# A chain of four graph layers: the attention layer as one loop over records, its scatters moved between layers

### What is the reference?

```python
h = relu(layernorm(x)); x = x + L0(h)    # edge network, sum by target, node network
h = relu(layernorm(x)); x = x + L1(h)    # relation layer
h = relu(layernorm(x)); x = x + L2(h)    # attention layer
h = relu(layernorm(x)); x = x + L3(h)    # message layer
...
# L1: w = alpha[type]; both directions of every edge
out = segment_sum(w * (h @ W)[dst], src) + segment_sum(w * (h @ W)[src], dst) + bias
# L2: 8 heads of 32
p = h @ W.T
a = sum(p[src] * a_src) + sum(p[dst] * a_dst) + sum(relu(attr @ We.T + be) * p[dst])   # per head
a = where(a >= 0, a, 0.2 * a)
ex = exp(a - segment_max(a, dst)[dst])
out = segment_sum(p[src] * ex / max(segment_sum(ex, dst)[dst], 1e-10), dst) + bias
# L3: 4 heads, 64 features a message, softmax over the edges of a target
out = segment_sum(messages(h[src]) * norm, dst)
```

### What was edited?

The relation layer adds its result to its own rows in SBUF as before, but writes all 10,000 of them in order to a new DRAM array `xc` with plain transfers, and scatters only the first tile of every group to x; the other three tiles of each group are loaded again from `xc` and scattered in the attention layer. The own rows of the last two groups (1,000 records) are fetched in the relation layer, and the scatters by target are spread over fewer steps. The attention layer is one loop: it gathers from `xc` by position, works with records along the free axis, keeps a running largest score, spreads the exponents of 8 heads over 256 rows by a matrix product, and stores x plus its sums in order to the last third of `xc`. The message layer gathers from `xc`, adds the row and scatters without accumulating.

```diff
 # records: positions in xc
+        dve.tensor_scalar(rc(D_AT_DST), part[:, 1, :], -1.0, None, ALU.add)
+        dve.tensor_scalar(rc(D_AT_SRC), part[:, 2, :], -1.0, None, ALU.add)
...
 # node network, GpSimd
-            per = R.NT * G // C.NT
-            for q in range(C.NT // G):
+            NQ = C.NT // G - C.LATER
+            spread = NQ - 2
+            for q in range(NQ):
...
-                R.put_by_dst(pool, range(q * per, (q + 1) * per))
+                if q < spread:
+                    R.put_by_dst(pool, range(q * R.NT // spread, (q + 1) * R.NT // spread))
...
 # relation layer, SyncE
+            for t in steps:
+                sp.wait_ge(rows_ready, t.g * 2 + 2)
+                sp.dma_start(rows_of(xc, t.g, G, TE), C.x_own[:, t.g * G:(t.g + 1) * G, :]).then_inc(kept, 16)
+            sp.wait_ge(kept, 16 * NG)
 # relation layer, GpSimd
             def store(t):
                 pool.wait_ge(rows_ready, t.g * 2 + 2)
                 pool.sem_inc(passed, 1)
-                for j in range(G):
-                    i = t.g * G + j
-                    pool.indirect_dma_start(out[:, :], IOA(C.put[:, i:i + 1], 0), C.x_own[:, i, :], None,
-                                            bounds_check=N - 1, oob_is_err=False).then_inc(put, 16)
+                i = t.g * G
+                pool.indirect_dma_start(out[:, :], IOA(C.put[:, i:i + 1], 0), C.x_own[:, i, :], None,
+                                        bounds_check=N - 1, oob_is_err=False).then_inc(put, 16)
             for t in steps[0:RB]:
                 fetch(t)
+            for i in range(C.NT - C.LATER * G, C.NT):
+                pool.indirect_dma_start(C.x_own[:, i, :], None, x1_dram[:, :], IOA(C.own[:, i:i + 1], 0),
+                                        bounds_check=N - 1, oob_is_err=False).then_inc(C.own_in, 16)
...
-def attention_scores(nc, K, A, V, out):
+def attention_layer(nc, K, A, V, C, xc, out):
+            def load_spare(t):                                  # SyncE
+                if t >= 1:
+                    sp.wait_ge(spare_put, 16 * SPARE * t)
+                for k in range(2):
+                    at = (2 * t + k) * GE + TE
+                    sp.dma_start(spare[:, k, :, :], xc[at:at + GE - TE, :].rearrange("(j p) d -> p j d", p=TE)) \
+                        .then_inc(spare_in, 16)
...
+            for t in (1, 2):                                    # GpSimd
+                fetch_dst(t)
+                fetch_src(t)
+            for t in range(NG):
+                put_spare(t)
+                if t + 3 < NG:
+                    fetch_src(t + 3)
+                    fetch_dst(t + 3)
...
+            def softmax(t):                                     # VectorE
+                b = t % 2
...
+                dve.scalar_tensor_tensor(out=score[:, :], in0=raw[:, :], scalar=0.2, in1=raw[:, :], op0=ALU.mult,
+                                         op1=ALU.max).then_inc(score_ready, 1)
...
+                dve.tensor_tensor_scan(upto[:, :], fence[:, b, 0:GE], score[:, :], most[:, 1 - b, GE - 1:GE], ALU.add,
+                                       ALU.max).then_inc(upto_ready, 1)
...
+                dve.tensor_tensor_scan(most[:, b, ::-1], fence[:, b, GE:0:-1], upto[:, ::-1], NEG, ALU.add, ALU.max) \
+                   .then_inc(most_ready, 1)
...
+            for t in range(NG + 2):
+                if t >= 2:
+                    add_up(t - 2, 0)
+                if t < NG:
+                    products(t)
+                if t >= 2:
+                    add_up(t - 2, 1)
+                if 1 <= t <= NG:
+                    weigh(t - 1)
+                    shares(t - 1)
+                if t + 2 < NG:
+                    shift(t + 2)
+                if t < NG:
+                    softmax(t)
+                if t + 2 < NG:
+                    norm.scales(dve, t + 2, t % 2)
+                if t < NG:
+                    sums(t)
...
+            def spread(t, c):                                   # TensorE
...
+                pe.matmul(p_src[:, 0:GE + 1], heads_t[:, c * P:(c + 1) * P], ex[:, t % 2, :], start=True, stop=True) \
+                  .then_inc(ex_spread, 1)
...
+            for t in range(NG + 2):
+                if t < NG:
+                    project(t, 0)
+                if t >= 2:
+                    back(t - 2, 1)
+                if t < NG:
+                    project(t, 1)
+                if 1 <= t <= NG:
+                    spread(t - 1, 0)
+                if t + 1 < NG:
+                    turn_attributes(t + 1)
+                    turn(t + 1, 0)
+                if 1 <= t <= NG:
+                    spread(t - 1, 1)
+                    turn_sums(t - 1)
+                if t + 1 < NG:
+                    turn(t + 1, 1)
+                if t < NG:
+                    pe.wait_ge(prod_ready, 2 * t + 2)
...
+                    for c in range(DC):
+                        mm = pe.matmul(p_s[:, 0:GE], heads[:, c, :], prod[:, c, :], start=(c == 0), stop=(c == DC - 1))
+                    mm.then_inc(s_mm, 1)
+                if 1 <= t <= NG:
+                    back(t - 1, 0)
...
-def attention_sums(nc, K, V, name, NHEAD, per_head, guard, out):
+def message_sums(nc, K, V, name, NHEAD, guard, xc, out):
...
                     pool.indirect_dma_start(out[:, :], IOA(idx[:, b, j:j + 1], 0), rows[:, b, j, :], None,
-                                            bounds_check=N - 1, oob_is_err=False,
-                                            compute_op=ALU.add).then_inc(put[b], 16)
+                                            bounds_check=N - 1, oob_is_err=False).then_inc(put[b], 16)
...
+                for c in range(2):
+                    dve.wait_ge(x3_in[b], t.round(2) * 16)
+                    dve.wait_ge(rows_scaled, t.g * 2 + c + 3)
+                    dve.tensor_tensor(rows[:, b, 2 * c:2 * c + 2, :], rows[:, b, 2 * c:2 * c + 2, :],
+                                      x3[:, b, 2 * c:2 * c + 2, :], ALU.add).then_inc(rows_ready, 1)
```

More of the change, by code:

```diff
@@ L356, with __init__ @@
 class Sorted:
-    def __init__(self, nc, ctx, rows):
+    LATER = 2
+    def __init__(self, nc, ctx, ctx_own, rows):
         def sb(name, shape, dt):
@@ L1241, in _, with relation_layer @@
             groups(pe, body)
-def relation_layer(nc, K, A, V, C, rec_d, x1_dram, out):
+def relation_layer(nc, K, A, V, C, rec_d, x1_dram, xc, out):
     N = out.shape[0]
@@ new lines, in attention_layer @@
+        heads_t = sb("heads_t", [NHEAD, D])
+        w_edge = sb("w_edge", [4, D])
+        bias = sb("bias", [TE, D])
+        low = sb("low", [NHEAD, 1])
+        x_src = sb("x_src", [TE, 2, G, D])
+        x_dst = sb("x_dst", [TE, DB, G, D])
+        h = sb("h", [TE, 2, 2 * G, D])
+        h_t = sb("h_t", [P, 2, 2, DC, GE])
+        attr_t = sb("attr_t", [4, 2, GE])
+        enc = sb("enc", [P, DC, GE])
+        prod = sb("prod", [P, DC, GE])
+        proj = sb("proj", [P, 2, DC, GE])
+        fence = sb("fence", [NHEAD, 2, GE + 1])
@@ new lines, in attention_layer @@
+        raw = sb("raw", [NHEAD, GE])
+        score = sb("score", [NHEAD, GE])
+        upto = sb("upto", [NHEAD, GE])
+        most = sb("most", [NHEAD, 2, GE])
+        less = sb("less", [NHEAD, GE + 1])
+        ex = sb("ex", [NHEAD, 2, GE + 1])
+        den = sb("den", [NHEAD, 2, GE])
+        den_old = sb("den_old", [NHEAD, 1])
+        wide = sb("wide", [P, DC, GE + 1])
+        m = sb("m", [P, DC, GE])
+        run = sb("run", [P, 2, DC, GE])
+        run_old = sb("run_old", [P, DC])
+        share = sb("share", [TE, 2, G, NHEAD])
@@ L1495, in attention_scores @@
+        x3 = sb("x3", [TE, 2, G, D])
+        spare = sb("spare", [TE, 2, G - 1, D])
+        p_t = [pb(f"p_t{c}", [P, 512]) for c in range(DC)]
+        p_e = pb("p_e", [P, 512])
+        p_dst = [pb(f"p_dst{c}", [P, 512]) for c in range(DC)]
+        p_src = pb("p_src", [P, 512])
+        p_s = pb("p_s", [NHEAD, 512])
+        p_r = pb("p_r", [TE, 2, D])
+        norm = Norm(nc, ctx, "al", sem, TE, 2 * G, K["eps"])
         w_in = sem("w_in")
-        setup = sem("setup")
+        heads_set = sem("heads_set")
@@ new lines, in attention_layer @@
+        wide_ready = sem("wide_ready")
+        old_ready = sem("old_ready")
+        den_ready = sem("den_ready")
+        den_turned = sem("den_turned")
+        den_held = sem("den_held")
+        share_ready = sem("share_ready")
+        m_ready = sem("m_ready")
+        run_old_ready = sem("run_old_ready")
+        run_ready = sem("run_ready")
+        row_scaled = sem("row_scaled")
+        back_mm = sem("back_mm")
+        x3_ready = sem("x3_ready")
+        x3_out = [sem(f"x3_out{b}") for b in range(2)]
@@ L1518, in attention_scores @@
+        spare_in = sem("spare_in")
+        spare_put = sem("spare_put")
         passed = sem("passed")
         block = ctx.enter_context(nc.Block())
-        def groups(eng, body):
-            over_groups(eng, NG, 2, 4, body)
-        first = [Step(0, b, 2, NG) for b in range(4)]
         @block.sync
```

(240 more changed lines are left out.)

385 lines of the change are left out of this document (164 added, 221 removed).

### What did one profiled run look like?

The page is one execution under the profiler, slowest core; times in us unless marked ns, Lnnn a source line. Parts: engine busy times, 40 slices in busy tenths (PEclk is TensorE's granted clock), DMA queues, the critical chain, the costliest instruction groups (busy, mean ns, idle before and its releaser), DMA issues. The chain is left out here.

```text
span 1761.5 us, 18644 instructions
## 1 busy us (share of the span) xinstructions
PE 1301.8 (74%) x5238; PEld 947.0 (54%) x5238; DVE 951.8 (54%) x2599; ACT 512.3 (29%) x1055; POOL 1088.7 (62%) x781
## 2 busy tenths in 40 slices
PE   6975994999989999999926666635989744336542
PEld 4754772666566666666625554523656544235542
DVE  6846874444544444444317766634666585424663
ACT  2422432333233333333303222202444300036200
POOL 7308656885087626887258888866665028855387
PEclk8997996999989999999967877775777855657665
DMA  8965433554435576666233222222222004422144
GB/s 269 273 178 124 63 33 94 145 145 144 143 99 146 146 146 191 197 194 196 93 86 75 70 70 72 72 59 70 50 60 55 0 8 44 48 64 61 14 44 47
DMA packets 153914, 180.08 MB, mean 102 GB/s; under 512 B 90846, under 2 KB 109656, under 8 KB 153856
## 3 DMA queue, kind: packets, MB, share of 16 engines
q0 software_dynamic: 108352, 64.71, 20.4%
q1 hardware_dynamic: 42990, 108.40, 20.0%
q10 hardware_dynamic: 2514, 6.30, 1.0%
HBM read 94.36 MB, written 88.01 MB: 104 GB/s over the span
## 5 line engine op out<-in xcount | busy, mean ns | idle before, releaser
L1235 PE MATMUL nn_p_o<-nn_w,nn_hid 128*128 128x256 f32 x1248 | 281.8, 384 | 10.0 <-ACT nn_hid L1168 10.0
L1217 PE MATMUL nn_p_h<-nn_h_t,nn_w 128*128 128x512 f32 (+1 forms) x640 | 278.6, 588 | 0.9 <-DVE nn_h_t L1129 0.9
L1235 PEld LDWEIGHTS nn_p_o<-nn_w,nn_hid 128*128 128x128 f32 x1248 | 235.4, 191 | 48.9 <-issue 17.1
L2061 POOL DMA_INDIRECT out_x<-a_rows,a_idx x80 | 176.1, 2201 | 76.8 <-issue 75.6
L1217 PEld LDWEIGHTS nn_p_h<-nn_h_t,nn_w 128*128 128x128 f32 x640 | 121.4, 192 | 135.4 <-issue 133.4
L341 POOL DMA_INDIRECT rec_by_node<-rc_rec,rc_rank x80 | 99.9, 1248 | 91.1 <-DVE rc_rank L334 58.4
L1554 POOL DMA_INDIRECT as_x<-out_x,as_idx x80 | 112.2, 1403 | 63.8 <-issue 34.7
L1103 POOL DMA_INDIRECT so_x_own<-agg,so_own x80 | 108.0, 1350 | 66.7 <-issue 66.4
L634 POOL DMA_INDIRECT agg<-em_rows,em_put_idx x40 | 82.0, 2050 | 95.2 <-issue 88.4
L1144 DVE TENSOR_TENSOR nn_x<-nn_x,nn_p_o 128x512 f32<-128x512 f32 x80 | 54.9, 687 | 145.9 <-PE nn_p_o L1235 141.7
L277 POOL DMA_INDIRECT rc_got<-node_table,rc_idx x80 | 109.6, 1370 | 27.0 <-issue 26.0
(11 more groups left out here) (262 smaller groups left out, 2542.1 us busy)
## 6 DMA issues: line engine op xcount, KB each, us to landing
agg<-nn_x SPq DMA_DIRECT2D x5, 4000.0 KB, 52.5
nn_x<-in_x SPq DMA_DIRECT2D x39, 512.0 KB, 5.4
nn_agg<-agg SPq DMA_DIRECT2D x39, 512.0 KB, 6.9
agg<-nn_x SPq DMA_DIRECT2D x39, 512.0 KB, 3.0
out_x<-nn_x SPq DMA_DIRECT2D x39, 512.0 KB, 7.5
em_ef_t<-in_edge_attr_t ACTq DMA_DIRECT2D x10, 500.0 KB, 10.0
rc_got<-node_table,rc_idx POOLq DMA_INDIRECT x80, 3.5
rec_by_node<-rc_rec,rc_rank POOLq DMA_INDIRECT x80
```

What stands on the lines that cost most here:

```text
L1217: mm = pe.matmul(p_h[k][:, 0:n], w1[:, c, k * P:(k + 1) * P], h_t[:, b, c, 0:n], start=(c == 0), stop=(c == DC - 1))
L1235: mm = pe.matmul(p_o[c][:, jj, :], hid[:, b, k, j * P:(j + 1) * P], w2[:, k, :], start=(k == 0), stop=(k == HC - 1))
L2061: pool.indirect_dma_start(out[:, :], IOA(idx[:, b, j:j + 1], 0), rows[:, b, j, :], None, bounds_check=N - 1, oob_is_err=False, compute_op= ...
```

### What were the times without the change?

| | |
|---|---|
| time, median | 1763.4 us |
| profiled execution | 1763.31 us, span 1761.5 us |
| PE busy | 1301.8 us (74%) |
| POOL (GpSimd) busy | 1088.7 us (62%) |
| DVE (VectorE) busy | 951.8 us (54%) |
| ACT (ScalarE) busy | 512.3 us (29%) |
| POOL, scatter of the sums L2061, x80 | 176.1 us busy, 76.8 idle before |
| POOL, gather of the scores loop L1554, x80 | 112.2 us busy, 63.8 idle before |
| POOL, relation gather L1315, x80 | 106.0 us busy, 28.5 idle before |
| POOL, relation scatter L1323, x80 | 106.5 us busy, 27.2 idle before |

### Faster or slower?

The edit saved 3.9% of the run time.

The changed kernel takes 1694.17 us (1691.14 to 1696.76) against 1762.8 before, four runs of each: a ratio of 0.961, 95% interval 0.958 to 0.9641, or 68.6 us less. The profiled span is 1689.2 us for 1761.5, 72.3 less.

A forecast was written before the change was run, and what follows sets the result against it. The prediction took GpSimd's row-by-row transfers to set the pace where the change acts, with VectorE next in the relation layer. Its sum was 1763 - 42 - 17 - 39 - 9 + 4 = 1660 us, range 1615 to 1705.

The forecast's parts named there:

- The relation layer, 42 us less: Relation layer: 108 GpSimd transfers for 160, VectorE then sets the pace at 10.8 us a group, about 216 us: 42 less.
- Ahead of it, 17 us: Before the relation layer's first gather: about 17 us of the delay from transfers that hold it back to 911.90 goes.
- The attention layer, 39 us less: Attention layer as one loop: 28 us a group, 280 in all, 35 to fill, 20 to drain: 335 us, 39 less.
- The rival of a loop that waits on itself: Attention loop takes 40 us a group, relation layer gains only 17 us ahead of it: about 1822 us; slower given 0.03.
- the likely case: Attention loop: some 22 us of VectorE work a group in a ring with TensorE and ScalarE, taken as 28 us.
- The last layer, 9 us less: Last layer: plain scatters cost 1.67 us for 3.16, but VectorE gets two more additions: 9 us less.
- Two more barriers: Two added barriers in the kernel cost about 4 us more.

### Why the forecast of the time held and two of its terms did not

The kernel became faster mainly because 60 of 80 scatters left the relation layer, where GpSimd's row of transfers set the pace, for the attention loop, where they cost nothing. With them put back alone the kernel took 1738.56 us for 1694.17, 44.4 more, the relation layer 272.5 us for 224.5, and the attention layer 371.3 us either way. Two smaller causes add to it: the last layer's scatters made accumulating again cost 16.2 us, and the eight gathers of own rows and the scatters by target put back ahead of the relation layer cost 11.7. Put back one at a time, the three give 72.3 us together, close to the 68.6 that the change gave. They need not add up: with the 60 scatters back, the eight gathers, free otherwise, seem to be paid too (the relation layer took 272.5 us, for 262.6 before the change). The rewritten attention layer gave only 2.4 us itself, but the move rests on it: it reads the rows from the new array `xc` and not from x, so the scatters to x may come later.

- **The relation layer, 42 us less: right.** Its 262.6 us became 224.5, 38.1 less, 11.2 us a group for the 10.8 assumed. (Twenty groups of 10.8 us are 216 us, which is 46.6 less and not the 42 in the sum; the 4.6 between are not accounted for.) The step was to price 160 transfers of GpSimd at 1.65 us and then to ask which engine comes next: VectorE is now the busiest, for 161.00 of 210 us, with GpSimd at 133.42. That VectorE and its waits set the pace is read from these busy times; no run tested it.
- **Ahead of it, 17 us: right in kind.** The transfers of own rows that held back the first gather of the relation layer were partly moved behind it, and it comes 14.3 us sooner. The eight gathers that moved into the layer cost it nothing: without them there it took 224.4 us.
- **The attention layer, 39 us less: the term that failed.** It gave 2.4. The step was "I take 28 us a group, 280 in all, with 35 to fill and 20 to drain", with VectorE's work and GpSimd's transfers (about 23 us a group) as the limits. From the last scatter before it to the softmax sums of the first group it took 72.8 us for 63 assumed (35 to fill and one group); the next nine groups 273.0 for 252; the drain, from there to the message layer's first gather, 25.5 for 20. The excess is 9.8 + 21.0 + 5.5 us, together 36. Seven of the nine came every 32.6 us, with VectorE busy for 20.4 of that and GpSimd for 17.7. So VectorE's work, put at some 22 us a group, was not too low; the waits on top of it were, with 6 us allowed and 12.2 measured. The last two groups, with no later group left to normalize, took 25.2 and 19.9.
- **What set the 32.6 us: a ring of two gates.** TensorE could not go on to the second half of a group's projections until VectorE had freed the one buffer for summed rows, for a group two back (a wait of 8.4 us), and that half also needed ScalarE's encoding of the edge attributes, which stood behind 4.7 us of work for later groups. VectorE then waited 2.2 us for the same encoding and 4.7 us for that half. With the same work in another order on both engines the loop took 27.2 us a group and the kernel 1654.01 us. TensorE's part of the new order alone gave 1694.12 us, nothing: the wait of 8.4 us became one of 11.2 us for ScalarE. ScalarE's part alone, as far as TensorE's old order allows it, gave 1675.81. Only both open the ring: 40.2 us, where the parts alone gave 0 and 18.4.
- **The rival of a loop that waits on itself** (40 us a group) was named, and it is what happened, at 32.6. It was priced, with a relation layer that itself gains nothing, at 1822 us, far outside the range, while the price for the likely case was a guess on top of the busy time; the loop went over a third of the way from 28 to 40.
- **The last layer, 9 us less: too small.** It gave 18.1. Scatters that replace rows took GpSimd 1.55 us each on average where accumulating ones had taken 2.20. VectorE was expected to set the pace near the old one, 10.1 us a group; the groups came every 8.6 us (nine steps, 1603.05 to 1680.13), so 13.6 us less, and from the first scatter of the last group to the end 9.1 us for 13.5, which had been left out of the sum.
- **Two more barriers (waits for all transfers of a stage to land), 4 us more:** not seen by themselves; from the last relation scatter to the next stage's first gather 10.3 us passed (1122.09 to 1132.40), 10.4 before (1174.46 to 1184.82).

The total, 1694 for a forecast of 1660, lies inside the range of 45 us either way, although the attention layer alone used up 36 of them. That the last layer gave 9 us more than forecast, an error of the other sign, is luck; without it the time would have been near 1703 us, just inside the range.

### What carries over to other kernels?

Work that fills an engine to the brim in one stage may be free in another: move it to a stage whose pace another engine, or a ring of waits, sets, and check by moving it back. When loops are merged, walk the program of every engine once around a group and write down what each instruction waits for; the busiest engine's work gives a floor, 20.6 us here (TensorE, 144.03 us in seven groups), and the ring gave 32.6. A long wait in a trace is not yet a price: if the next instruction has a gate of its own that opens at nearly the same time, removing the first gives little or nothing (none of the 40.2 us here), and both have to go.

### What did the runs show of the hardware that was not expected?

TensorE's wait cost more than its length. The granted clock in windows of the changed kernel, in one group (us, PE busy, PEclk, DMA, GB/s): the first half of the projections, the idle time, the second half's beginning, its end.

```profile
1281.50:1287.00 5.50, 5.25 (x14) 1.00 0.52 150
1287.00:1295.00 8.00, 0.00 (x0) 0.65 0.19 59
...
1298.10:1303.20 5.10, 5.07 (x6) 0.52 0.30 74
1303.20:1307.00 3.80, 3.04 (x9) 1.00 0.29 74
```

The first half ran at 2.4 GHz (1.00); after 8 us without a matmul and 1.19 us of transpositions the clock was at 1.2 GHz (0.52), and the same products took 2.03 and 3.36 us where the first half had taken 1.10 and 1.94: 2.3 us more in every group, inside the ring. The Trainium skill, "TensorE: Matmul & The Clock Gate", Part 1: The HAM clock gate, says that an idle array goes back to 1.2 GHz; the rows agree. With the work of TensorE and ScalarE in the other order (the run of 1654.01 us) the second half ran at full clock (1.10 and 1.94 us again), but the slow stretch only moved to a later place in the group:

```profile
1306.20:1310.00 3.80, 0.96 (x5) 0.90 0.11 36
1310.00:1313.00 3.00, 1.89 (x2) 0.50 0.21 45
1313.00:1317.00 4.00, 4.00 (x15) 0.50 0.37 101
1317.00:1321.00 4.00, 4.00 (x15) 0.50 0.64 148
1321.00:1325.00 4.00, 4.00 (x11) 0.77 0.35 101
```

TensorE had worked for 0.96 of 3.8 us before it and was then at 1.2 GHz for 11 us, eight of them without a pause; the matmuls of the scores took 3.20 us there for 1.84 in the changed kernel, and TensorE was busy for 22.6 us a group (158.17 in seven) for 20.6. So how much of the 40.2 us came from the clock is not shown.

A plain scatter of 125 rows of 1 KB took GpSimd 1.19 us at best and came every 1.50 us, an accumulating one 1.98 us and every 2.28: accumulating in DRAM cost GpSimd, which issues the transfer, 0.8 us more for each (0.6 on the mean, 2170 ns for 1547, with the accumulation alone put back). Why 8 of the 40 plain scatters of the last layer, the second one in each of its first eight groups, took 2.77 to 3.13 us stays open.

Two table loads a group on ScalarE, 1.28 us each, were off the path: that before the exponents began at 1288.42 and ended before their input came, at 1292.45, and after the other ScalarE still waited 6.78 us for VectorE. The Trainium skill, "ScalarE: Activation LUTs", What ACT_TABLE_LOAD costs, gives about 1283 ns for the load, which the rows bear out.
